# An attention and MoE layer on one core: SP's queue reordered, the second batch's projections two steps later, POOL's bias, the reciprocal and dense products moved

## The chip, the cores and the metric

One core of a Trainium2 chip runs the whole program. The metric is the device time of one execution in microseconds (us). A profile is one execution, recorded by the hardware; the other times are executions without it.

## What is computed

The reference is one transformer layer on 8 batches of 512 tokens of width 128, in float32. Modulated layer norm, then attention with 16 heads of depth 8 and low-rank projections, then a dense MLP (128 to 512 to 128, gelu), each with a gated residual; then a mixture of experts with one shared expert, 8 routed experts and the best two of them per token.

```python
Q = jnp.einsum('bsd,dhr,hre->bhse', x, q_U, q_V) + q_b[None, :, None, :]
scores = jnp.einsum('bhse,bhte->bhst', Q, K) * scale
scores = jnp.where(causal[None, None], scores, jnp.asarray(-1000000000.0, scores.dtype))
attn = jax.nn.softmax(scores, axis=-1)
ctx = jnp.einsum('bhst,bhtd->bhsd', attn, V)
h = hidden_states + ctx @ out_U @ out_V + out_b
hmid = jax.nn.gelu(x2 @ fc1_U @ fc1_V + fc1_b, approximate=True)
routed = jnp.einsum('teo,te->to', eo, comb)
return shared + routed.reshape(b, s, -1)
```

## The kernel before

The order of work is written by hand for each of the five engines. The attention stage goes in numbered steps n from -9 to 39, and each engine has a function `step(n)` that issues its share of step n: SP at line 661, POOL at 862, ACT at 1050, PE at 1364, DVE at 1737. One step treats one head group (4 heads of a batch); 8 batches of 4 groups make 32. In step n, PE does the S1 products (lines 1289, 1294) of group n + 3, from which DVE takes the row maxima (`take_max`, line 1735), the S2 products (1330, 1334) of group n, whose exponentials ACT takes (1007), and the contexts (1351) of group n - 1. S1 and S2 are the same scores, computed twice: the maximum has to be there before the exponential.

Scores have float32 accuracy out of bf16 products: ACT and POOL split q and k into three bf16 parts, SP stores them as stacks of six products to DRAM (`store_stack`, line 577: `q_d`, `k_d`) and loads them, by head group, into the layout that the products want (`load_stack`, line 595, into `arena`). A load group is four DMAs, for q and k of both halves of the heads. PE's S1 waits for its group's loads (line 1283). The negated maxima take the same way: POOL splits them (`split_max`, 846 to 860), PE transposes them (1308), ACT copies them out (1038), SP stores them (`store_max`, 620) and loads them as three more rows of the stack (`load_max`, 630).

A table of offsets (line 86) says in which step a batch's jobs stand: `batch_at(n, offset)` is the batch whose job with this offset falls into step n, a batch being four steps. T transposes the normalised tokens (PE 1229), Q and K are projections (1257, functions `project` and `project_v` with V at 1264), and PE's results wait in PSUM until ACT empties them (1016 to 1023). B is the output bias product (1223). So batch 1's T and Q stand in step -5, its stacks are loaded in steps -2 to 0.

After a batch's four contexts, SP stores the last (`store_ctx`, 638), loads the sums of its exponentials (646) and the contexts in another layout (`ctx_t`, 649) in step 6 of the batch; DVE takes the reciprocals (1758), SP stores and spreads them (656, 659: `rec_rows`), POOL multiplies (`ctx_n`, 878), and PE projects.

SP's part of a step, before, is in this order: loads of stacks, sums and contexts, store of the maxima, store of q and k, store of a context, load of the maxima, store and spread of the reciprocals. A queue issues in order; an instruction that waits for a semaphore holds up all behind it.

The dense stage is a loop on PE (lines 1498 to 1522) over batches with fc1 (1421), fc2 (1429), shared expert (1437, 1451), transposes (1460) and router (1470); after it 39 tiles of tokens go through the experts (1533, 1543).

Of the kernel before, what the change touches and what calls it, by code (L numbers as in the profile page):

```python
# [34 lines left out]
ALU = mybir.AluOpType  # L35
# [53 lines left out]
NORM_EARLY = 3  # L89
SMALL_STEP, BIAS_STEP, MOD_STEP = -7, -4, -2  # L90
# [32 lines left out]

def act_order():

    order = []
    for n in range(FIRST_STEP, LAST_STEP + 1):
        order.extend((name, batch_at(n, AT[name])) for name in "TQKVU" if batch_at(n, AT[name]) is not None)
    return order

def ring_order():
# [7 lines left out]
    def one(n, *names):  # L140
        for name in names:
            if batch_at(n, AT[name]) is not None:
                order.append((name, batch_at(n, AT[name])))

    for n in range(FIRST_STEP, LAST_STEP + 1):
        m = n + LAG
        if n == BIAS_STEP:
            order.append(("B", 0))
        units(m, 0, 1, 2, 3, 4, 5)
# [4 lines left out]
        one(n, *(name for name in "QKU" if not beside(name, batch_at(n, AT[name]))))  # L154
# [104 lines left out]
def adaln_block(nc, a, out):  # L259

    ctx = ExitStack()
    with ctx:
# [73 lines left out]
        def attend():  # L336
# [94 lines left out]
            def beside_until(n):  # L431
                return max([0] + [BY_ACT[one] + 1 for one in BESIDE if GROUPS * one[1] + AT[one[0]] < n])
# [121 lines left out]
            with nc.Block() as block:  # L554
                @block.sync
                def _(sp):
# [19 lines left out]

                    def store_stack(b, m):
# [7 lines left out]
                        if m == 0:  # L585
                            stored_q = q_stored if b == 0 else qk_stored
                            sp.dma_start(dst[:, 0:3], part[:, 0:3]).then_inc(stored_q, 16)
                            sp.dma_start(dst[:, 3:5], part[:, 0:2]).then_inc(stored_q, 16)
                            sp.dma_start(dst[:, 5:6], part[:, 0:1]).then_inc(stored_q, 16)
# [50 lines left out]
                    def load_ctx(b):  # L640
# [3 lines left out]
                        wait(sp, rec_ready, b)  # L644
                        cells = ctx_d[b % 2].rearrange("(j r) g s -> r j g s", j=JH)
                        sp.dma_start(sums[:], cells[DH].rearrange("j g s -> j (g s)").rearrange("j (c s) -> j c s", s=HEADS * S // P)).then_inc(sum_loaded, 16)
                        wait(sp, ctx_ready, b)
# [4 lines left out]
                    def move_rec(b):  # L652

                        wait(sp, rec_ready, b + 1)
                        wait(sp, rec_loaded, 16 * b)
                        sp.dma_start(rec_d.rearrange("h (c s) -> (h c) s", s=HEADS * S // P), recs[:]).then_inc(rec_stored, 16)
                        wait(sp, rec_stored, 16 * (b + 1))
                        wait(sp, ctx_ready, b)
                        sp.dma_start(rec_rows[:], rec_d.unsqueeze(1).to_broadcast([HEADS, DH, S])).then_inc(rec_loaded, 16)

                    def step(n):
                        for g, later in ((0, 0), (1, 0), (2, 1), (3, 2)):
                            b = batch_at(n, LOAD_AT + later)
                            if b is not None:
                                load_stack(b, g, "k" if b == 0 and g == 0 else "qk")
                        if batch_at(n, CTX_AT) is not None:
                            load_ctx(batch_at(n, CTX_AT))
                        if 0 <= n + LAG - 1 < NG:
                            store_max(n + LAG - 1)
                        if batch_at(n, K_OUT_AT - 1) is not None:  # L670
                            store_stack(batch_at(n, K_OUT_AT - 1), 0)
                        if batch_at(n, K_OUT_AT) is not None:
                            store_stack(batch_at(n, K_OUT_AT), 1)
# [1340 lines left out]
```

## Time and profile before

| what | us |
|---|---|
| three runs | 705.11, 706.01, 699.75 |
| their median | 705.11 |
| the profiled execution | 699.11 |
| its span | 697.4 |
| busy in it: PE, DVE, ACT, POOL | 598.3 (86%), 450.0 (65%), 407.7 (58%), 301.5 (43%) |

The span is the time from the first to the last instruction in the trace; the execution's own time has 1.7 us more. TensorE's granted clock, in the windows, is 1.00 at 2.4 GHz and 0.50 at 1.2 GHz; its mean over the span is 0.957.

### The profile page before, as it was taken

How to read it: one execution, taken by the hardware profiler on the slowest of the kernel's cores; microseconds unless marked ns; L12 is line 12 of the kernel's file. 1: busy time of each engine (PE TensorE's matmuls, PEld its weight loads, DVE VectorE, ACT ScalarE, POOL GpSimd, SP SyncE). 2: the span in 40 equal slices, each digit the busy share in tenths (PEclk: the TensorE clock that was granted, in tenths of full speed). 3: DMA queues.
4: the chain of work that ended last, by engine and by line, in shares of the span. 5: the costliest groups of instructions: out<-in, count | busy, mean ns of one | idle time of the engine just before them, and what ended most of it. 6: DMA issues, size and time to landing. Idle time of an engine off the chain costs nothing.

```text
span 697.4 us, 16609 instructions
## 1 busy us (share of the span) xinstructions
PE 598.3 (86%) x5841; PEld 394.5 (57%) x5841; DVE 450.0 (65%) x1346; ACT 407.7 (58%) x718; POOL 301.5 (43%) x478
## 2 busy tenths in 40 slices
PE   3788888888888888788858887999897999999997
PEld 2543434444344444344414575766666999999993
DVE  5758988888899977678812878777772222222227
ACT  0431778677677777567747564676434555555550
POOL 4232434243443606231313448666770545445452
PEclk9869899999999999989979998999999999999999
DMA  9652243443343433431642501211236777787869
GB/s 201 194 172 74 72 132 102 142 142 111 114 153 121 164 108 129 140 114 52 182 145 96 151 24 50 81 51 50 75 106 189 210 237 222 225 228 226 239 208 326
DMA packets 85842, 100.40 MB, mean 144 GB/s; under 512 B 13808, under 2 KB 67736, under 8 KB 85664
## 3 DMA queue, kind: packets, MB, share of 16 engines
q1 hardware_dynamic: 76608, 86.53, 41.4%
q0 software_dynamic: 4544, 9.45, 3.8%
q10 hardware_dynamic: 4608, 3.35, 1.9%
q8 instruction: 48, 0.79, 0.5%
q14 instruction: 34, 0.28, 0.1%
HBM read 59.89 MB, written 37.31 MB: 139 GB/s over the span
## 4 chain that ended last, share of the span: by engine, by line
PE 45%; DVE 12%; DMA 12%; issue 9%; SPq 9%; POOL 6%; ACT 6%; POOLq 0%; ACTq 0%; DVEq 0%
PE ps_r L1543 7%; PE ps_s L1533 7%; DVE row_max L1735 6%; PE ps_pv L1351 6%; PE ps_pv L1429 4%; DMA arena<-slots_d 3%; POOL slots_d L931 3%; DMA k_d<-arena_early 2%; PE ps_r L1289 2%; PE ps_r L1294 2%; PE ps_s L1437 2%; PE ps_s L1334 2%; SPq L612 2%; DMA ctx_t<-ctx_d 2%; DMA arena<-y_d 2%
## 5 line engine op out<-in xcount | busy, mean ns | idle before, releaser
L1735 DVE TENSOR_REDUCE row_max<-ps_r 128x1 f32<-128x384 f32 (+3 forms) x384 | 211.3, 594 | 40.5 <-PE ps_r L1294 37.5
L1007 ACT ACTIVATE arena<-ps_s 128x1024 f32<-128x1024 f32 (+1 forms) x192 | 168.4, 881 | 79.6 <-PE ps_s L1334 77.6
L977 POOL DMA_INDIRECT y_d<-arena,target x78 | 74.8, 959 | 86.4 <-DVE arena L1942 74.2
L1351 PE MATMUL ps_pv<-arena 128*32 128x512 f32 (+3 forms) x1024 | 93.7, 464 | 0.0
L1289 PEld LDWEIGHTS ps_r<-ident_h,later_q 64*128 64x128 bf16 x768 | 24.6, 94 | 116.5 <-DVE row_max L1735 78.9
L1938 DVE TENSOR_TENSOR arena<-ps_r,arena_early 128x256 f32<-128x256 f32 x39 | 16.5, 424 | 107.8 <-PE ps_r L1543 107.8
L1289 PE MATMUL ps_r<-ident_h,later_q 64*128 64x64 bf16 (+1 forms) x768 | 49.1, 205 | 39.7 <-DVE row_max L1735 39.3
L931 POOL DMA_INDIRECT slots_d<-arena,slots x64 | 65.7, 1026 | 18.2 <-issue 17.9
L1294 PE MATMUL ps_r<-arena 48*128 48x384 bf16 (+3 forms) x512 | 69.9, 305 | 0.0
L1334 PE MATMUL ps_s<-arena 51*128 51x256 bf16 (+3 forms) x512 | 69.6, 306 | 0.0
L1543 PEld LDWEIGHTS ps_r<-arena 128*128 128x128 f32 x480 | 58.2, 192 | 1.5
L1164 ACT ACTIVATE arena<-ps_s,arena 128x256 f32<-128x256 f32 x120 | 50.3, 470 | 14.0 <-PE ps_s L1533 13.2
L1543 PE MATMUL ps_r<-arena 128*128 128x128 f32 x480 | 58.3, 275 | 0.0
L1533 PE MATMUL ps_s<-arena 128*128 128x256 f32 x240 | 56.8, 379 | 0.0
L1330 PE MATMUL ps_s<-ident_h,later_k 64*128 64x64 bf16 (+1 forms) x768 | 48.5, 202 | 7.8 <-ACT max_rows L1038 6.7
L1330 PEld LDWEIGHTS ps_s<-ident_h,later_k 64*128 64x128 bf16 x768 | 35.3, 97 | 26.7 <-ACT arena L1007 13.2
L1533 PEld LDWEIGHTS ps_s<-arena 128*128 128x128 f32 x240 | 43.3, 190 | 4.6
L1351 PEld LDWEIGHTS ps_pv<-arena 128*32 128x32 f32 x1024 | 24.4, 112 | 29.4 <-issue 16.0
L1122 ACT ACTIVATE arena<-ps_s,cols 128x512 f32<-128x512 f32 x32 | 21.6, 685 | 31.6 <-PE ps_s L1437 31.0
L793 POOL TENSOR_TENSOR var_eps<-moments,ln_eps 128x4 f32<-128x4 f32 x24 | 4.9, 202 | 80.5 <-DVE moments L1559 80.5
L852 POOL TENSOR_SCALAR neg_part<-row_max 128x16 bf16<-128x16 f32 x32 | 8.2, 255 | 68.4 <-DVE row_max L1735 68.3
L878 POOL TENSOR_TENSOR ctx_n<-ctx_t,rec_rows 128x512 f32<-128x512 f32 x8 | 10.2, 1274 | 62.7 <-DMA rec_rows<-rec_d 62.7
(240 smaller groups left out, 1116.5 us busy)
## 6 DMA issues: line engine op xcount, KB each, us to landing
arena<-in_ew SPq DMA_DIRECT2D x30, 514.0 KB
ctx_d<-ctx_raw SPq DMA_DIRECT2D x32, 256.0 KB, 2.6
arena<-q_d SPq DMA_DIRECT2D x64, 96.0 KB, 2.7
arena<-k_d SPq DMA_DIRECT2D x64, 96.0 KB, 2.7
arena<-slots_d SPq DMA_DIRECT2D x39, 132.0 KB
arena_early<-in_ew SPq DMA_DIRECT2D x9, 514.0 KB
arena<-y_d SPq DMA_DIRECT2D x8, 512.0 KB, 6.4
q_d<-arena_early SPq DMA_DIRECT2D x8, 384.0 KB, 2.5
```

Source lines behind the costliest of these rows:

```text
L931: pool.indirect_dma_start(slots_d[:], bass.IndirectOffsetOnAxis(ap=slots[:, c, i:i + 1], axis=0), n3x[:, c, i, :], None).then_inc(scattere ...
L977: pool.indirect_dma_start(y_d[:], bass.IndirectOffsetOnAxis(ap=target[:, k, c:c + 1], axis=0), res[:, k, c, :], None).then_inc(put[k], 16)
L1007: act.activation(dst, src, ACT.Exp, scale=SCALE).then_inc(exp_done, 1)
L1164: act.activation(x_hidden[:, k, f], ps_s2[:, 2 * (k % 2) + f // 2, (f % 2) * SLOTS:(f % 2 + 1) * SLOTS], ACT.Relu, bias=x_w[k][:, FF + NF ...
L1289: pe.matmul(banks[half][:, :, at:at + HALF], stationary[whole], near, start=(at == keys - P), stop=False, skip_group_check=True)
L1294: mm = pe.matmul(banks[half][:, k, :], q_st[b % 2][rows, g, j // 2, i * P:(i + 1) * P], k_st[b % 2][rows, g, j // 2, 0:keys], start=False, ...
L1330: pe.matmul(banks[half][:, :, at:at + HALF], stationary[whole], near, start=(at == 0), stop=False, skip_group_check=True)
L1334: mm = pe.matmul(banks[j % 2][:, k // 2, :], k_st[b % 2][rows, g, j // 2, kt * P:(kt + 1) * P], q_st[b % 2][rows, g, j // 2, kt * P:S], st ...
L1351: mm = pe.matmul(ps_pv[32 * j:32 * j + 32, kt * P:S], v_sb[b % 2][:, kt, GROUPS * j + g, :], probs[:, p % 2, at:at + length], start=(kt == ...
L1533: mm = pe.matmul(ps_s2[:, 2 * (k % 2) + f // 2, (f % 2) * SLOTS:(f % 2 + 1) * SLOTS], x_w[k][:, f * P:(f + 1) * P], tok_t[:, k], start=Tru ...
L1543: mm = pe.matmul(ps_s1[:, k % 2, c * P:(c + 1) * P], x_hidden[:, k, f, c * P:(c + 1) * P], x_w[k][:, FF + f * D:FF + (f + 1) * D], start=( ...
L1735: dve.reduce_max(row_max[:, m % 2, js[0] % 2, j:j + len(js), i], src, AXIS.X).then_inc(max_taken, 1)
```

## The change

It has six parts.

1. `HELD = 2`: T, Q and K of batch 1, the store of its stacks and its loads come two steps later: T and Q in step -3, K in -2, its K store in -1, and its loads of group g in step g. Loads of all other batches now go one group a step, and in SP's step they stand behind the store of the maxima, a context's store and the K store, ahead of the load of the maxima. The store of q goes to the step's end.
2. The first batch's stacks are stored part by part as each of its three parts exists (`store_first_stacks`), in place of q first and k after it.
3. SP's step begins with the store of a context and, where they are due, the sums; the spread of the reciprocals and the contexts in their other layout come one step later, in that order.
4. DVE takes the reciprocals after unit 9 of its step in place of unit 10.
5. POOL adds the output bias in the third step of a batch, right behind `split_max`, in place of the fourth step's end (line 900); PE's bias product goes from step -4 to -3, behind the contexts.
6. In the dense loop PE gets 18 products of the identity with `w_fc1` (128 by 512) whose results nobody reads (`keep_busy`): two each at n = 2, 3, 4 behind the transposes, at n = 8, 9, 10 ahead of the counts, at n = 11, 12 ahead of the shared expert's second layer and ahead of the first tile.

SP's queue, step 1 (of batch 2 the K store; `max_d` the maxima, `q_d` and `k_d` the stacks), before:

```order
L620 DMA max_d<-max_rows 48x128
L591 DMA k_d<-arena_early 128x3x512
L592 DMA k_d<-arena_early 128x2x512
L593 DMA k_d<-arena_early 128x512
L630 DMA arena<-max_d 3x1024 x2
L609 DMA arena<-q_d 48x2x512
L612 DMA arena<-k_d 48x2x512
```

and after, where the loads are those of batch 1's group 1:

```order
L656 DMA max_d<-max_rows 48x128
L627 DMA k_d<-arena_early 128x3x512
L628 DMA k_d<-arena_early 128x2x512
L629 DMA k_d<-arena_early 128x512
L645 DMA arena<-q_d 48x2x512
L648 DMA arena<-k_d 48x2x512
L645 DMA arena<-q_d 48x2x512
L648 DMA arena<-k_d 48x2x512
L666 DMA arena<-max_d 3x1024 x2
```

The rows at the end of the first piece are the next step's loads, for batch 2; the load of the maxima now has a load group of the own step ahead of it.

SP's queue, the steps 6 and 7 of the first batch (`sums`, `recs` and `rec_rows` are the softmax's divisors, `ctx_t` its contexts), before:

```order
L646 DMA sums<-ctx_d 128x1x64
L649 DMA ctx_t<-ctx_d 32x1x512 x4
L620 DMA max_d<-max_rows 48x128
L638 DMA ctx_d<-ctx_raw 128x512
L630 DMA arena<-max_d 3x1024 x2
L656 DMA rec_d<-recs 128x64
L659 DMA rec_rows<-rec_d 128x1x512
```

and after:

```order
L674 DMA ctx_d<-ctx_raw 128x512
L682 DMA sums<-ctx_d 128x1x64
L656 DMA max_d<-max_rows 48x128
L688 DMA rec_d<-recs 128x64
L645 DMA arena<-q_d 48x2x512
L648 DMA arena<-k_d 48x2x512
L645 DMA arena<-q_d 48x2x512
L648 DMA arena<-k_d 48x2x512
L666 DMA arena<-max_d 3x1024 x2
L674 DMA ctx_d<-ctx_raw 128x512
L694 DMA rec_rows<-rec_d 128x1x512
L697 DMA ctx_t<-ctx_d 32x1x512 x4
```

The sums are now second in their step (two load groups stood ahead of them before), and the spread of the reciprocals is a step later with the contexts behind it.

PE at the change from the preparation to the first S1 products, before (`ps_s`, `ps_r`, `ps_pv` are PSUM banks, `w_qkv` weights):

```order
L1218 MATMUL ps_s<-arena 128x128 x4
L1229 MATMUL ps_r<-ident,arena_early 128x128 x4
L1257 MATMUL ps_s<-arena_early,w_qkv 128x256 x2
L1223 MATMUL ps_r<-w_out,arena 128x128
L1257 MATMUL ps_s<-arena_early,w_qkv 128x256 x2
L1271 MATMUL ps_pv<-later_q,ident_b 128x512 x2
L1289 MATMUL ps_r<-ident_h,later_q 128x2x64 x4
```

and after:

```order
L1259 MATMUL ps_s<-arena 128x128 x4
L1314 MATMUL ps_pv<-later_q,ident_b 128x512 x2
L1332 MATMUL ps_r<-ident_h,later_q 128x2x64 x4
L1337 MATMUL ps_r<-arena 128x128 x4
L1314 MATMUL ps_pv<-later_q,ident_b 128x512 x2
L1332 MATMUL ps_r<-ident_h,later_q 128x2x64 x4
L1337 MATMUL ps_r<-arena 128x256 x4
L1314 MATMUL ps_pv<-later_q,ident_b 128x512 x2
L1332 MATMUL ps_r<-ident_h,later_q 128x64 x4
L1337 MATMUL ps_r<-arena 128x384 x2
L1264 MATMUL ps_r<-w_out,arena 128x128
L1270 MATMUL ps_r<-ident,arena_early 128x128 x4
```

Transposes (line 1270 now), bias product and both projections of batch 1 left the stretch ahead of the first S1 and stand between S1 products of the first two steps.

The diff, cut to its core; in lines left out, `stack_at` takes the place of `batch_at` for T, Q and K on ACT, POOL and PE too, and `load_ctx` and `move_rec` are split into `load_sums`, `store_rec` and `load_rec_and_ctx`:

```diff
-NORM_EARLY = 3
-SMALL_STEP, BIAS_STEP, MOD_STEP = -7, -4, -2
+NORM_EARLY, BIAS_AT = 3, 2
+SMALL_STEP, BIAS_STEP, MOD_STEP = -7, -3, -2
+HELD = 2
...
+def stack_at(n, offset):
+
+
+    if n == GROUPS + offset + HELD:
+        return 1
+    b = batch_at(n, offset)
+    return None if b == 1 else b
...
+                    def store_first_stacks():
+
+                        q, k = (of[0].rearrange("k p s -> p k s") for of in (q_d, k_d))
+                        q_part, k_part = qk_part[:, 0], qk_part[:, 1]
+                        sp.wait_ge(act_emptied, BY_ACT["Q", 0] + 1)
+                        sp.dma_start(q[:, 5:6], q_part[:, 0:1]).then_inc(q_stored, 16)
+                        sp.wait_ge(act_emptied, BY_ACT["K", 0] + 1)
+                        sp.dma_start(k[:, 0:3], k_part[:, 0:1].to_broadcast([P, 3, S])).then_inc(qk_stored, 16)
+                        sp.wait_ge(qk_mid, 1)
+                        sp.dma_start(q[:, 3:5], q_part[:, 0:2]).then_inc(q_stored, 16)
+                        sp.wait_ge(qk_low, 1)
+                        sp.dma_start(q[:, 0:3], q_part[:, 0:3]).then_inc(q_stored, 16)
+                        sp.wait_ge(qk_mid, 2)
+                        sp.dma_start(k[:, 3:5], k_part[:, 1:2].to_broadcast([P, 2, S])).then_inc(qk_stored, 16)
+                        sp.wait_ge(qk_low, 2)
+                        sp.dma_start(k[:, 5:6], k_part[:, 2:3]).then_inc(qk_stored, 16)
...
                     def step(n):
-                        for g, later in ((0, 0), (1, 0), (2, 1), (3, 2)):
-                            b = batch_at(n, LOAD_AT + later)
+                        if 0 <= n - 2 < NG:
+                            store_ctx(n - 2)
+                        if batch_at(n, CTX_AT) is not None:
+                            load_sums(batch_at(n, CTX_AT))
+                        if batch_at(n, CTX_AT + 1) is not None:
+                            load_rec_and_ctx(batch_at(n, CTX_AT + 1))
+                        if 0 <= n + LAG - 1 < NG:
+                            store_max(n + LAG - 1)
+                        if batch_at(n, CTX_AT) is not None:
+                            store_rec(batch_at(n, CTX_AT))
+                        if stack_at(n, K_OUT_AT) == 0:
+                            store_first_stacks()
+                            load_stack(0, 0, "q")
+                        elif stack_at(n, K_OUT_AT) is not None:
+                            store_stack(stack_at(n, K_OUT_AT), 1)
+                        for g in range(GROUPS):
+                            b = stack_at(n, LOAD_AT + g)
                             if b is not None:
                                 load_stack(b, g, "k" if b == 0 and g == 0 else "qk")
-                        if batch_at(n, CTX_AT) is not None:
-                            load_ctx(batch_at(n, CTX_AT))
-                        if 0 <= n + LAG - 1 < NG:
-                            store_max(n + LAG - 1)
-                        if batch_at(n, K_OUT_AT - 1) is not None:
-                            store_stack(batch_at(n, K_OUT_AT - 1), 0)
-                        if batch_at(n, K_OUT_AT) is not None:
-                            store_stack(batch_at(n, K_OUT_AT), 1)
-                            if batch_at(n, K_OUT_AT) == 0:
-                                load_stack(0, 0, "q")
-                        if 0 <= n - 2 < NG:
-                            store_ctx(n - 2)
                         if 0 <= n + LAG - 1 < NG:
                             load_max(n + LAG - 1)
-                        if batch_at(n, CTX_AT) is not None:
-                            move_rec(batch_at(n, CTX_AT))
+                        if stack_at(n, K_OUT_AT - 1) not in (None, 0):
+                            store_stack(stack_at(n, K_OUT_AT - 1), 0)
...
+                        b = batch_at(n, BIAS_AT)
+                        if b is not None:
+                            if b == 0:
+                                pool.wait_ge(dve_emptied, BY_DVE["B", 0] + 1)
+                            pool.wait_ge(xn_ready, NT * (b + 1))
+                            hh = h_sb[:, NT * b:NT * (b + 1), :]
+                            pool.tensor_tensor(hh, hh, out_bias[:].unsqueeze(1).to_broadcast([P, NT, D]), ALU.add).then_inc(h_biased, 1)
+                        b = stack_at(n, K_AT)
...
-                        wait(pe, act_emptied, beside_until(n))
+                        held = BESIDE[:BESIDE.index((name, b))]
+                        if held:
+                            pe.wait_ge(act_emptied, BY_ACT[held[-1]] + 1)
...
-                        if n == BIAS_STEP:
-                            bias_product()
                         if m == 0:
-                            pe.wait_ge(small_copied, 4)
...
+                        if n == BIAS_STEP:
+                            bias_product()
+                        if stack_at(n, T_AT) is not None:
+                            transpose_x(stack_at(n, T_AT))
...
+                    def keep_busy(count, into):
+
+                        for k in range(count):
+                            pe.matmul(into, ident[:], w_fc1[:], start=True, stop=True)
+
                     tail = {0: range(MERGE, MERGE + 2), 1: range(MERGE + 2, MERGE + 4), 4: range(MERGE + 4, LAST_STEP + 1)}
                     for n in range(0, B + L2_LAG):
+                        if n >= B and n < B + 3:
+                            pe.wait_ge(n3t_out, n - 2)
+                            keep_busy(2, ps_s1[:, 0, :])
...
                             transpose_n3(n - 2)
+                        if n in (2, 3, 4):
+                            pe.wait_ge(summed, n)
+                            keep_busy(2, ps_pv[:])
+                        if n >= B + 3:
+                            keep_busy(2, ps_s1[:, 0, :])
...
                         if n - L2_LAG == B - 1:
+                            keep_busy(2, ps_s1[:, 0, :])
                             turn(0)
...
-                            if u == 10 and batch_at(n, CTX_AT) is not None:
+                            if u == 9 and batch_at(n, CTX_AT) is not None:
                                 b = batch_at(n, CTX_AT)
                                 dve.wait_ge(sum_loaded, 16 * (b + 1))
```

## Rows read from the trace of the kernel before

**Rows 1.** Windows, attention stage: us, each engine's busy time, granted clock, DMA share, GB/s

```profile
116.00:338.50 222.50, 188.46 (x2760) 93.11 (x2762) 182.88 (x436) 160.91 (x226) 82.08 (x172) 0.97 0.39 124
```

**Rows 2.** PE timeline, steps 1 to 5 begin: start, us, line, [idle before <-releaser]

```profile
79.71 0.29 PE L1289 MATMUL ps_r<-ident_h,later_q 64*128 64x128 bf16 x4 [0.64 <-DVE row_max L1735]
88.65 0.29 PE L1289 MATMUL ps_r<-ident_h,later_q 64*128 64x128 bf16 x4 [0.65 <-DVE row_max L1735]
97.50 0.29 PE L1289 MATMUL ps_r<-ident_h,later_q 64*128 64x128 bf16 x4 [0.90 <-DVE row_max L1735]
107.04 0.29 PE L1289 MATMUL ps_r<-ident_h,later_q 64*128 64x128 bf16 x4 [0.65 <-DVE row_max L1735]
116.00 0.29 PE L1289 MATMUL ps_r<-ident_h,later_q 64*128 64x128 bf16 x4 [0.64 <-DVE row_max L1735]
```

**Rows 3.** Timeline of SP's queue, steps 1 and 3

```profile
86.08 0.31 SPq L620 DMA_DIRECT2D max_d<-max_rows  x1
88.03 0.68 SPq L630 DMA_DIRECT2D arena<-max_d  x2
106.47 0.54 SPq L609 DMA_DIRECT2D arena<-q_d  x1
108.34 0.60 SPq L612 DMA_DIRECT2D arena<-k_d  x1
```

**Rows 4.** DMA issues, loads of stacks: count, KB each, median us from issue to landing

```profile
arena<-k_d SPq DMA_DIRECT2D x64, 96.0 KB, 2.7
```

**Rows 5.** Timelines of SP, DVE and PE around two late reciprocals

```profile
172.04 0.57 SPq L646 DMA_DIRECT2D sums<-ctx_d  x1
172.31 0.29 PE L1289 MATMUL ps_r<-ident_h,later_q 64*128 64x128 bf16 x4 [0.65 <-DVE row_max L1735]
174.92 0.55 DVE L1758 RECIPROCAL recs<-sums 128x64 f32<-128x64 f32 x1 [2.76 <-DMA sums<-ctx_d]
176.49 0.29 PE L1289 MATMUL ps_r<-ident_h,later_q 64*128 64x128 bf16 x4 [2.51 <-DVE row_max L1735]
185.99 0.29 PE L1289 MATMUL ps_r<-ident_h,later_q 64*128 64x128 bf16 x4 [0.65 <-DVE row_max L1735]
293.81 0.40 PE L1289 MATMUL ps_r<-ident_h,later_q 64*128 64x128 bf16 x4 [2.96 <-DVE row_max L1735]
```

**Rows 6.** Timelines of POOL and PE, the output bias and a wait for the split

```profile
146.62 1.28 POOL L900 TENSOR_TENSOR h_sb<-h_sb,out_bias 128x512 f32<-128x512 f32 x1
266.96 0.24 PE L1308 MATMUL ps_s<-ident_b,neg_part 128*48 128x128 bf16 x1 [1.36 <-POOL neg_part L860]
```

**Rows 7.** Timelines of SP and PE ahead of the first S1 products

```profile
34.35 1.18 SPq L612 DMA_DIRECT2D arena<-k_d  x2
36.59 1.11 PE L1229 MATMUL ps_r<-ident,arena_early 128*128 128x128 f32 x4
40.54 0.63 PE L1223 MATMUL ps_r<-w_out,arena 128*128 128x128 f32 x2
42.19 2.05 PE L1257 MATMUL ps_s<-arena_early,w_qkv 128*128 128x256 f32 x4 [1.02 <-ACT arena_early L1023]
45.03 0.40 PE L1289 MATMUL ps_r<-ident_h,later_q 64*128 64x128 bf16 x4
```

**Rows 8.** Windows with a low granted clock, columns as in rows 1

```profile
133.00:136.20 3.20, 3.05 (x26) 0.95 (x28) 2.23 (x7) 1.17 (x2) 1.62 (x5) 0.50 0.26 77
177.40:180.60 3.20, 3.20 (x32) 0.98 (x29) 2.54 (x6) 1.75 (x2) 0.25 (x1) 0.50 0.10 37
402.60:405.80 3.20, 3.20 (x17) 3.20 (x17) 2.31 (x12) 1.34 (x8) 1.41 (x3) 0.50 0.00 0
```

**Rows 9.** Timeline of SP's queue, the last batch's context loads

```profile
379.07 2.58 SPq L649 DMA_DIRECT2D ctx_t<-ctx_d  x4
```

**Rows 10.** Timeline of PE, two of the fc2 products of the dense stage

```profile
401.34 5.45 PE L1429 MATMUL ps_pv<-w_fc,arena 128*128 128x128 f32 x32
414.40 3.82 PE L1429 MATMUL ps_pv<-w_fc,arena 128*128 128x128 f32 x32
```

More of the change, by code:

```diff
@@ L121, in beside, with one_at, step_of @@
     return b is not None and (name == "V" or name in "QK" and b > 0 or name == "U" and GROUPS * b + AFTER_T_AT < NG)
+def one_at(n, name):
+    return (stack_at if name in "TQK" else batch_at)(n, AT[name])
+def step_of(name, b):
+    return GROUPS * b + AT[name] + (HELD if b == 1 and name in "TQK" else 0)
 def act_order():
@@ L127, in act_order @@
     for n in range(FIRST_STEP, LAST_STEP + 1):
-        order.extend((name, batch_at(n, AT[name])) for name in "TQKVU" if batch_at(n, AT[name]) is not None)
+        order.extend((name, one_at(n, name)) for name in "TQKVU" if one_at(n, name) is not None)
     return order
@@ L141, in one @@
         for name in names:
-            if batch_at(n, AT[name]) is not None:
-                order.append((name, batch_at(n, AT[name])))
+            if one_at(n, name) is not None:
+                order.append((name, one_at(n, name)))
     for n in range(FIRST_STEP, LAST_STEP + 1):
         m = n + LAG
+        units(m, 0, 1, 2, 3, 4, 5)
         if n == BIAS_STEP:
             order.append(("B", 0))
-        units(m, 0, 1, 2, 3, 4, 5)
         one(n, "T")
@@ L153, in ring_order @@
         units(m, 8, 9)
-        one(n, *(name for name in "QKU" if not beside(name, batch_at(n, AT[name]))))
+        one(n, *(name for name in "QKU" if not beside(name, one_at(n, name))))
         units(m, 10, 11)
@@ L431, in beside_until @@
             def beside_until(n):
-                return max([0] + [BY_ACT[one] + 1 for one in BESIDE if GROUPS * one[1] + AT[one[0]] < n])
+                return max([0] + [BY_ACT[one] + 1 for one in BESIDE if step_of(*one) < n])
             def max_turned():
@@ L585, in store_stack @@
                         if m == 0:
[L586 to L589, printed above, removed]
+                            sp.dma_start(dst[:, 0:3], part[:, 0:3]).then_inc(qk_stored, 16)
+                            sp.dma_start(dst[:, 3:5], part[:, 0:2]).then_inc(qk_stored, 16)
+                            sp.dma_start(dst[:, 5:6], part[:, 0:1]).then_inc(qk_stored, 16)
                         else:
@@ L1082, in step @@
                             exp_unit(n, 5)
-                        if batch_at(n, Q_AT) is not None:
-                            empty_qk(batch_at(n, Q_AT), 0)
+                        if stack_at(n, Q_AT) is not None:
+                            empty_qk(stack_at(n, Q_AT), 0)
                         if b is not None:
@@ L1738, in step @@
                         m = n + LAG
[L1739 to L1742 removed]
                         for u in range(NS1):
+                            if u == 6 and n == BIAS_STEP:
+                                dve.wait_ge(small_done, 2)
+                                dve.wait_ge(small_loaded, 16 * SMALL)
+                                dve.tensor_tensor(out_bias[:], ring("B", 0)[:, 0:D], out_b_all, ALU.add).then_inc(dve_emptied, 1)
                             if 0 <= m < NG:
```

59 lines of the change are left out of this document (23 added, 36 removed).

## The prediction

> **What bounds the kernel now.** I read the stages by their windows first, then the step starts on TensorE, then the queue of SyncE inside a step, then the single waits that make a step long. In the attention stage TensorE is busy 188 us of 222.5 and VectorE 183 [rows 1]: neither has room, and there is no single bound to take away. A step begins with the S1 products of a head group, and its length is the distance of two such starts: 8.94, 8.85, 9.54 and 8.96 us for steps 1 to 4 [rows 2]; step 3 is the longer one because transposes and a query projection stand in it. So each microsecond that TensorE stands still in a step moves all later steps. The reader is to see in the SP rows that the store of the row maxima, in step 1, is issued at 86.08, 6.37 us into the step [rows 3]: it waits for work from the middle of the step, and whatever stands behind it on that queue starts in the last third of the step. That is the place on which this change turns.
>
> **The new wait (adds).** The second batch's stacks are now loaded in steps 0 to 3, one head group each, behind the store of the maxima, and S1 needs each of them at the start of the very next step; before, they were there long ahead. Four loads take 1.87 us from the first issue to the last [rows 3], and one lands 2.7 us after its issue [rows 4]. So group 0 is there at 6.37 + 0.31 + 1.87 + 2.7 = 11.25 us after the start of step 0, and a step with a key projection lasts 8.96 (step 4, the like of step 0): TensorE waits 2.3 us. In step 1 the key store of the third batch stands ahead of the loads; from the end of the maxima's store to the next load of that queue it takes 1.64 (86.39 to 88.03, [rows 3]): 12.89 against 8.94, a wait of 3.95. In step 2 a load group of the third batch is ahead instead, 2.47 long (106.47 to the end of the last, 108.94): 13.72 against 8.85, 4.9. In step 3 too, and the transposes that stand ahead of the maxima in TensorE (1.11 at half clock, 0.55 at full [rows 7]) shift the store: 14.27 against 9.54, 4.7. Sum 15.8 us. Nothing hides it: behind the waiting S1 product stand all other products of the step, and VectorE, ScalarE and the contexts wait for those. Bounds: 0, if loads reach TensorE before the step's own end, and 20, if each of the four waits is as long as the longest.
>
> **Its price in clock.** A wait has cost more than itself: in the step that starts at 172.31 TensorE waited 2.51, and the step took 13.68 where its like takes 9.54 [rows 2, 5], which is 4.14 more. The difference of 1.6 is work at the lower clock: 177.4 to 180.6 has a granted clock of 0.50, the 1.2 GHz level [rows 8]. Three of the four new waits are longer than 2.51; I take 1.6 for each, 4.8. Bounds: 0 and twice that.
>
> The Trainium skill (TensorE: Matmul & The Clock Gate, Part 1: The HAM clock gate) says that the array falls back to its cold level after it has been idle through a whole stretch of its own counting. The trace here does not bear this out alone: 133.0 to 136.2 has 0.50 too, with TensorE busy 3.05 of 3.20 us [rows 8]. By the rule alone the shortest wait would cost no clock and the longer ones might; without this term the sum would be 702.0.
>
> **The start (removes and adds).** The transposes and both projections of the second batch leave the stretch ahead of the first S1, which now starts at 45.03. The last two of its first loads are issued from 34.35 to 35.53, and one lands 2.7 after its issue, so the second of them near 37.65; TensorE is free by then, so the first S1 can start 7.4 us earlier [rows 4, 7]. The same work comes back inside steps -3 and -2, at full clock: 0.55 transposes, 1.03 for each of two projections (2.05 now, at half clock), 0.3 bias product, and V, which stands in the same buffer behind the query projection and waits as the key projection did from 40.54 to 42.19, 1.65 [rows 7]. Half clock on a part of it, taken as 0.5. Together 5.1, so -2.3. Bounds: -5 (VectorE's own pace hides the projections) and -0.5.
>
> **What goes in the steady steps.** The reciprocal has to wait for the sums, which SP issues at 172.04 behind that step's loads, and they come at 174.92; TensorE stood 2.51 at 176.49 and, in another batch, 2.96 at 293.81 [rows 5]. These cost 4.1 and, with the same 1.6, 4.6. In the new order the sums stand first in SP's step behind one store. SP reaches it after the previous step's maxima, key store and load group: 6.37 + 0.31 + 1.64 + 2.47 + 0.7 is 11.5, minus 8.94 and with half a microsecond for that store some 3.0 us into the step. They land 2.9 later, at 5.9. The reciprocal, after unit 10, was due at 174.92 - 2.76 = 172.16, just ahead of the next step's start at 172.31 and so 8.8 into its own; after unit 9 a twelfth of a step earlier, 8.1. So 2.2 us of margin, and both stalls go. POOL: the bias add of 1.28 that stood ahead of the split of the maxima moves behind it, and the wait of 1.36 on that split goes [rows 6]. Together -10.1. Bounds: -1.4 (both stalls stay) and -14 (smaller waits of the same kind go as well). What is late next: the normalised context, whose parts are loaded a step later, and which then stands directly ahead of a split; no step of the sum rests on it.
>
> **The hand-over to the dense stage.** For the last batch nothing covers the chain. The four context loads (2.58 us, at 379.07) were issued long before the reciprocal came back; now they stand behind it [rows 9]. Up to 2 us later, half of it on the path: +1.0. Bounds 0 and 2.6.
>
> **The dense stage.** Eighteen products that compute nothing fill TensorE's waits. fc2's 32 products take 3.82 us at full clock and 5.45 where the clock had dropped, and 402.6 to 405.8 shows 0.50 [rows 8, 10]. One such drop avoided is 1.6; I take -1.5 for the whole. The fillers themselves (32 of the 128-wide in 3.82 make 0.12 each, so a 512-wide one is some 0.48 by this estimate) stand in waits for VectorE and ScalarE. Bounds: 0, where the clock falls all the same, and -3.3, two drops avoided; +2 if the fillers end later than the waits. The expert tiles behind it have no changed instruction.
>
> **Sum**, against the profiled execution of 699.11 us (span 697.4 and 1.7 around it): -2.3 + 15.8 + 4.8 - 10.1 + 1.0 - 1.5 = +7.7, so **706.8 us**. The three runs shown lie at 699.75, 705.11 and 706.01; the profile is 0.9% below their median. I don't add the whole difference to the median: runs that are longer most likely hold more late sums, as the waits at 176 and 293 show, and the change takes these away. Against 705.11 it is +0.2%; 1% of the median, 7.05 us, is about what a measurement of this kernel can tell from no change.
>
> **Rivals.**
> First, the stacks come in time. For it: the steps' lengths are set by VectorE as well as TensorE [rows 1], and a stalled step lets SP catch up with its queue. Against it: SP's store of the maxima follows TensorE in the same step, so a stall shifts it too. With no new wait at all 15.8 + 4.8 go, 686.2; with half of it 696.5. Chance 0.25.
> Second, slower: the sums stay late. Place: SP's queue between the steps 5 and 6 of a batch, where the key store and a load group now stand in one step. It decides from the point where the sums are issued later than 8.1 - 2.9 = 5.2 us into the step, 2.2 later than I work out; one key store that makes the loads behind it wait for its landing does that. Then 4.1 + 4.6 are not gained: 715.5. Chance 0.18.
> Third, the clock takes twice what I count behind the four waits: +4.8, 711.6, and with no gain in the dense stage 713.1. For it: the step at 172.31 shows that a wait is paid for again behind it. Against it: of that step's 13.68 us only some three show the low clock [rows 5, 8]. Chance 0.13.
> That the fillers do not hold the clock (708.3) is within the forecast.
>
> **How the numbers follow.** Forecast 0.44, within 1% of the median (698.1 to 712.2); faster by over 1% 0.25, from the first rival; slower by over 1% 0.31, from the second and third. The range of 8 in 10 runs from 693, between half and all of the first rival, to 716, the second. The forecast's own range is 700 to 712.
>
> **What would show each step.** After the change: TensorE waits of 2 to 5 us at the start of steps 1 to 4, put down to the loads of q and k stacks, and none if I am wrong; a low granted clock behind them; the first S1 near 37.7; no wait of VectorE ahead of the reciprocals and none of TensorE for POOL's split; the last normalised context some 2 us later after its reciprocal; fc2 at 3.8 in place of 5.45. If the steps 1 to 4 are 9 us long, the largest term is wrong and the kernel is faster; if a reciprocal still waits 2 us, the second rival holds.

## The result and the profile after

The changed kernel takes 714.48 us (median of 10 runs, 712.05 to 718.04), the kernel before 704.08 (10 runs, 697.03 to 707.51): a ratio of 1.0167, interval 1.0127 to 1.0208. It is slower by 1.7%. A ratio here leaves out executions more than 1.5% above the fastest of their kernel, so it can differ a little from that of the medians. The prediction was 706.8, no change, with 0.31 on slower; the time lies inside its range of 693 to 716, and outside its likeliest case.

The profiled executions are 699.11 and 711.72 us, 12.6 apart. Where the 12.6 came up is read by cutting both spans at the same places of the program: the first S1 product, the starts of step 0, of step 5 and of step 28 (the last with S1). Windows of the kernel before, columns as in rows 1:

```profile
45.03:69.50 24.47, 20.62 (x173) 8.11 (x173) 20.35 (x44) 4.32 (x8) 5.97 (x15) 0.95 0.37 116
69.50:116.00 46.50, 38.76 (x558) 19.37 (x559) 41.58 (x105) 34.03 (x49) 17.63 (x39) 0.93 0.29 92
116.00:338.39 222.39, 188.35 (x2756) 93.00 (x2757) 182.77 (x436) 160.91 (x226) 81.97 (x172) 0.97 0.39 124
338.39:697.40 359.01, 321.84 (x2213) 253.36 (x2213) 178.62 (x652) 194.34 (x418) 179.58 (x220) 0.97 0.53 160
```

and of the changed kernel:

```profile
37.50:67.79 30.29, 24.91 (x187) 10.92 (x187) 22.33 (x55) 7.45 (x13) 8.03 (x16) 0.89 0.29 91
67.79:139.04 71.25, 47.34 (x557) 21.46 (x558) 41.99 (x105) 34.93 (x50) 17.50 (x39) 0.74 0.22 71
139.04:351.13 212.09, 183.84 (x2755) 91.71 (x2756) 182.42 (x436) 161.13 (x226) 81.38 (x171) 0.99 0.41 132
351.13:710.00 358.87, 333.14 (x2249) 256.06 (x2249) 178.77 (x652) 194.12 (x418) 180.57 (x220) 0.99 0.54 160
```

The first S1 starts 7.5 us earlier and step 0 only 1.7: -1.7. Steps 0 to 4 take 71.25 in place of 46.50: +24.75, with the same products (558 and 557), for which TensorE is busy 47.34 in place of 38.76, and a mean clock of 0.74. Steps 5 to 27 take 10.3 less. From step 28 to the end nothing changes (-0.1), though the clock is higher there. The sum is 12.6.

The waits of TensorE at the starts of steps 1 to 4 in the changed kernel (line 1332 is 1289 of before), which answer to rows 2:

```profile
79.94 0.40 PE L1332 MATMUL ps_r<-ident_h,later_q 64*128 64x128 bf16 x4 [2.07 <-DMA arena<-k_d]
95.28 0.40 PE L1332 MATMUL ps_r<-ident_h,later_q 64*128 64x128 bf16 x4 [4.68 <-DMA arena<-k_d]
111.06 0.40 PE L1332 MATMUL ps_r<-ident_h,later_q 64*128 64x128 bf16 x4 [6.25 <-DMA arena<-k_d]
127.71 0.40 PE L1332 MATMUL ps_r<-ident_h,later_q 64*128 64x128 bf16 x4 [5.59 <-DMA arena<-k_d]
```

and SP's queue in step 1, which answers to rows 3:

```profile
88.68 0.32 SPq L656 DMA_DIRECT2D max_d<-max_rows  x1
89.05 0.41 SPq L627 DMA_DIRECT2D k_d<-arena_early  x1
...
90.66 0.55 SPq L645 DMA_DIRECT2D arena<-q_d  x1
...
92.53 0.60 SPq L648 DMA_DIRECT2D arena<-k_d  x1
```

The last load is issued at 92.53 and TensorE goes on at 95.28, 2.75 later: a landing. The store of the maxima stands 8.74 us behind the step's start (79.94), not 6.37, because the step's first half runs at half clock. Windows of the wait at 95.28 and of the time behind two of the waits:

```profile
92.00:95.40 3.40, 0.12 (x4) 0.13 (x6) 0.00 (x0) 0.00 (x0) 2.20 (x6) 0.50 0.63 190
95.40:99.40 4.00, 4.00 (x40) 1.47 (x42) 1.77 (x6) 1.12 (x2) 0.00 (x0) 0.57 0.04 14
127.80:132.00 4.20, 4.20 (x40) 1.49 (x44) 1.64 (x5) 1.02 (x1) 0.00 (x0) 0.50 0.06 21
```

TensorE is busy for the whole of the 4 us behind the wait, at the 1.2 GHz level. The low clock delays the maxima and with them the loads, but it delays the end of the step's own products by as much: in step 1 TensorE begins to wait 10.66 us into the step, where before it did 8.29 us into it, and the store of the maxima is as much later, 2.37. So the waits do not grow by the clock; each step behind a wait does.

### The profile page after: what moved, and what is told of

It is laid out like the page before. It is cut to its first block, busy times and chain, and to the rows that moved or that the text cites. A ratio compares the mean times of both kernels' runs of the same rounds, so it can differ in the third digit from the quotient of the medians.

```text
span 710.0 us, 16682 instructions
## 1 busy us (share of the span) xinstructions
PE 612.6 (86%) x5877; PEld 396.9 (56%) x5877; DVE 447.7 (63%) x1346; ACT 408.0 (57%) x718; POOL 301.7 (42%) x478
## 4 chain that ended last, share of the span: by engine, by line
PE 50%; DVE 15%; DMA 10%; issue 9%; SPq 7%; ACT 5%; POOL 3%; ACTq 0%; POOLq 0%; DVEq 0%
PE ps_pv L1394 8%; PE ps_s L1589 7%; PE ps_r L1599 7%; DVE row_max L1791 7%; PE ps_r L1332 3%; PE ps_s L1479 3%; PE ps_r L1337 3%; DMA arena<-slots_d 3%; PE ps_s L1377 2%; PE ps_pv L1471 2%; DMA rec_rows<-rec_d 2%; PE ps_r L1493 2%; DMA arena<-y_d 2%; SPq L645 2%; DMA arena<-k_d 2%
## 5 line engine op out<-in xcount | busy, mean ns | idle before, releaser
L1394 PE MATMUL ps_pv<-arena 128*32 128x512 f32 (+3 forms) x1024 | 95.9, 472 | 0.0
```

The costliest lines, as they stand in the source:

```text
L1394: mm = pe.matmul(ps_pv[32 * j:32 * j + 32, kt * P:S], v_sb[b % 2][:, kt, GROUPS * j + g, :], probs[:, p % 2, at:at + length], start=(kt == ...
```

## The experiments

"e1" below is the changed kernel with the loads first; several others are edits of it. All ratios are to the kernel before, run on the same chip.

**1. The second batch's loads first.**

```diff
                     def step(n):
+                        for g in range(GROUPS):
+                            if stack_at(n, LOAD_AT + g) == 1:
+                                load_stack(1, g)
                         if 0 <= n - 2 < NG:
                             store_ctx(n - 2)
...
-                            if b is not None:
+                            if b not in (None, 1):
                                 load_stack(b, g, "k" if b == 0 and g == 0 else "qk")
```

> The changed kernel with one edit: the second batch's four load groups are issued at the beginning of SP's steps 0 to 3, ahead of the context's and the maxima's stores; all else as changed. Theory A (the loads stand behind the store of the maxima, so PE waits 15.8 us at the starts of steps 1 to 4, and half clock behind the waits costs 9 more): these four waits vanish, steps 0 to 3 last 9 to 10 us each, and the kernel takes 25 us less than the changed one, about 690. Rival B (moving the projections two steps later costs by itself, the loads' place being a small part): 700 to 712. Rival C (the waits come back as other waits, since the key store of the second batch lands too late for its first load): about 700, with one wait left at step 1.

Measured: 691.24 us, ratio 0.9773 (0.9743 to 0.9803), 23 us below the changed kernel by the medians. Windows of it, from the same cuts:

```profile
38.31:68.86 30.55, 25.20 (x188) 10.92 (x188) 22.31 (x55) 7.42 (x13) 8.05 (x16) 1.00 0.28 90
68.86:117.38 48.52, 40.56 (x557) 19.88 (x558) 41.62 (x105) 34.53 (x50) 17.66 (x39) 0.89 0.33 105
117.38:331.57 214.19, 186.49 (x2755) 92.23 (x2756) 182.58 (x436) 161.28 (x226) 82.04 (x172) 0.98 0.39 131
```

Steps 0 to 4 take 48.52 in place of 71.25. Theory A holds, B and C fall: the place of four load groups in one queue is the whole loss.

**2. The second batch not held.** `HELD = 0` in place of 2.

> The changed kernel with HELD = 0: the second batch's projections, stores and loads stand where they stood before; all else as changed. Theory A: the waits at steps 1 to 4 and their half clock go (-25 us), the start gives back the 1.7 us that the delay brought, 691 to 692. Rival B (the other parts are no gain either): about 704, the time of before.

Measured: 693.42 us, ratio 0.9809 (0.9764 to 0.9854). As theory A has it, within 2 us; the two steps' delay of the projections is worth about what e1 has over this kernel, 2.2 us, which these intervals can't tell from nothing.

**3. Products in the waits.**

```diff
+                            if u == 0 and b == 1:
+                                spare = bank("S", NS1 * m)
+                                for k in range((4, 8, 9, 9)[g]):
+                                    pe.matmul(spare, ident[:], w_fc1[:], start=True, stop=True)
                             if u == 0:
                                 pe.wait_ge(st_loaded[g], 64 * (b + 1))
```

> The changed kernel with 4, 8, 9 and 9 products more on PE (identity by w_fc1, result overwritten) ahead of the waits for the second batch's stacks in steps 1 to 4; the waits stay. Theory A: half clock behind the waits is a cost of its own (9 us: 6.7 in steps 0 to 3, 2.3 in step 4), and products in the waits keep the clock, so 704 to 708. Rival (the steps are long for the waits alone, and the low clock costs nothing that SP's loads don't cost anyway): 713 to 716.

Measured: 711.51 us, ratio 1.0111 (1.0076 to 1.0147): neither. One such product takes 0.92 us (four in 3.70), not the 0.48 that I had estimated from the 128-wide ones: such a product leaves two records in the trace (x8 for four), and 0.48 is the time of one record. They ran on behind the landing. Hence a second run with (2, 4, 5, 5):

> As the run with filled waits, with half as many products (2, 4, 5 and 5): there one such product took 0.92 us, not the 0.48 it was counted at, and the last of them ended up to 2.4 us after the loads had landed, which hid the answer. Theory A: the clock stays at 1.00 in steps 0 to 4, these last about 11.3, 12.9, 13.8, 14.3 and 9.0 us (61 against 71.3 in the changed kernel), and the kernel takes 704 to 707. Rival (the low clock costs nothing by itself): 713 to 716.

Measured: 704.40 us, ratio 1.0056 (1.0019 to 1.0094). Its windows, steps 0 to 4 and step 4 alone:

```profile
67.93:130.95 63.02, 53.69 (x589) 25.17 (x590) 41.70 (x105) 34.72 (x50) 17.49 (x39) 0.95 0.25 80
122.00:131.00 9.00, 7.88 (x119) 3.81 (x121) 7.26 (x20) 6.50 (x10) 1.99 (x3) 1.00 0.10 30
```

63.0 us against 71.25 for the same steps with the same loads behind the same store. Useless products, put where TensorE would stand still, give back 8 of the 25 us in the profile, and about as much by the ratios (1.0056 for 1.0167). From the end of a step's own products to the next S1, products and wait together, it is 4.85, 6.33 and 5.65 us at the starts of steps 2 to 4, as long as the waits of the changed kernel (4.68, 6.25, 5.59), while steps 1 to 4 are 2.3, 1.6, 2.2 and 2.4 us shorter. So the low clock is a cost of its own, and the waits, which it does not lengthen, are the rest.

**4. Without the 18 products in the dense stage.** `range(0)` in `keep_busy`.

> The changed kernel without its 18 products that nobody reads (the waits ahead of them stay). Theory A: they keep the clock up in the dense stage and are worth 1.5 us, 714.5 to 717. Rival: the dense stage is held by VectorE and POOL, they are worth nothing, 714; or they stand in the way, 712 to 713.

Measured: 714.02 us, ratio 1.0137 (1.0110 to 1.0165): no difference. Rows of fc2, with the products:

```profile
412.67 1.88 PE L1543 MATMUL ps_pv<-w_fc,ident 128*128 128x512 f32 x4
...
415.96 3.82 PE L1471 MATMUL ps_pv<-w_fc,arena 128*128 128x128 f32 x32
...
427.40 3.82 PE L1471 MATMUL ps_pv<-w_fc,arena 128*128 128x128 f32 x32
```

and without:

```profile
415.55 5.45 PE L1471 MATMUL ps_pv<-w_fc,arena 128*128 128x128 f32 x32
...
428.61 5.45 PE L1471 MATMUL ps_pv<-w_fc,arena 128*128 128x128 f32 x32
```

They do what they are for: these two fc2, of the third and the fourth batch, take 3.82 with them and 5.45 without, and from the third fc1 to the eighth it is 73.8 us with them (408.19 to 482.03) and 77.2 without (407.77 to 485.00). But one pair of them takes 1.88 itself, more than the 1.6 that a drop costs, and six of the nine pairs stand behind the eighth fc1. There the lead is lost, as the next section tells.

**5. SP's order, or the number of loads ahead?** e1 still had the gain of the steps 5 to 27. The new order of SP's step was to be its cause. First e1 with the old order, but one load group a step (loads, sums, contexts, store of the maxima, q, k, context, load of the maxima, reciprocals; reciprocal after unit 10):

```diff
                     def step(n):
+                        for g in range(GROUPS):
+                            b = stack_at(n, LOAD_AT + g)
+                            if b is not None:
+                                load_stack(b, g, "k" if b == 0 and g == 0 else "qk")
+                        if batch_at(n, CTX_AT) is not None:
+                            load_sums(batch_at(n, CTX_AT))
+                            load_contexts(batch_at(n, CTX_AT))
+                        if 0 <= n + LAG - 1 < NG:
+                            store_max(n + LAG - 1)
...
+                        if batch_at(n, CTX_AT) is not None:
+                            store_rec(batch_at(n, CTX_AT))
+                            load_rec(batch_at(n, CTX_AT))
```

> The kernel with the second batch's loads first, and in it SP's step in the order of before (loads of all batches, sums and contexts, store of the maxima, q, k, context, load of the maxima, reciprocals' store and spread in one step) with the reciprocal after unit 10; loads stay one group a step. Theory A (the sums stand behind loads that wait for a key store, which made two reciprocals late and cost 8.7 us): 696 to 701 with PE waits of 2 to 3 us in one or more of the steps after a key store. Rival (one load group a step in place of two ahead of the sums is enough): 690 to 693, no such wait.

Measured: 685.31 us, ratio 0.9722 (0.9662 to 0.9782), and in a second measurement 684.47, ratio 0.9776 (0.9721 to 0.9831). Of the second was expected:

> The kernel of the old queue once more, with more rounds: 685 was the lowest median so far. It should be 2.4 to 2.9% below the kernel before.

It is the fastest of all, 2.2 to 2.8% below the kernel before, and theory A falls: with the old order no reciprocal makes TensorE wait. The rival's 690 to 693 was too slow as well. Its window of the steps 5 to 27:

```profile
118.21:326.75 208.54, 182.01 (x2756) 91.31 (x2757) 182.57 (x436) 160.96 (x226) 83.65 (x173) 1.00 0.42 134
```

208.5 against 214.2 in e1. The second theory (D) was then put to the kernel before, with one edit:

```diff
-                        for g, later in ((0, 0), (1, 0), (2, 1), (3, 2)):
-                            b = batch_at(n, LOAD_AT + later)
+                        for g in range(GROUPS):
+                            b = batch_at(n, LOAD_AT + g)
```

> The kernel before with one edit: the loads of stacks go one head group a step, at their old place at the step's beginning; all else as before. Theory D (formed on the run with the old queue: what freed the reciprocals is that one load group stands ahead of the sums in place of two, 2.5 us less, and not the new order of SP's step): the two late reciprocals are gone, 0.8 to 1.6% below the kernel before, 694 to 698. Theory A (the order does it): no faster than before by more than 0.5%.

Measured: 694.08 us, ratio 0.9881 (0.9828 to 0.9934): this one edit alone brings 8 us by the medians. Its profiled execution, 695.65, is only 3.5 below that of before. The window of its steps 5 to 27:

```profile
117.35:337.07 219.72, 186.61 (x2755) 92.38 (x2756) 187.09 (x436) 161.61 (x226) 83.16 (x173) 0.98 0.39 127
```

and a row of VectorE in them:

```profile
184.00 2.29 DVE L1582 SCALAR_TENSOR_TENSOR h_sb<-arena_early,rstd 128x128 f32<-128x128 f32 x2
```

No reciprocal waits for its sums in these steps, so the shorter queue frees them. But the steps take only 2.7 us less than before (222.39), because other waits have come up: three for VectorE (1.77, 2.26 and 2.40 us, each behind a row like the one shown, which the last section explains) and two for POOL's split (1.20 and 1.24). And the reverse, e1 with the loads two groups, one, one again:

> The kernel with the second batch's loads first, and in it the other batches' loads two groups in their first step again, then one, one, at the new place in SP's step. Theory A (the order, with the sums ahead of everything, is enough by itself): no reciprocal waits, 690 to 692. Theory D: the step's queue is 2.5 us longer in the step after a key store, and with it what follows a batch's sums; late maxima or contexts, 693 to 698.

Measured: 708.35 us, ratio 1.0111 (1.0073 to 1.0150), 17 us above e1 and more than D had. No reciprocal waits for its sums in the steps 5 to 27 here either: the new order frees them by itself, and this part of theory A holds. But the new order needs the spread loads for another reason: without them PE waits for POOL's split in the steps 12, 16, 20 and 24 (four such rows, 3.10, 2.22, 2.34 and 2.56; the first and the last):

```profile
190.49 0.24 PE L1354 MATMUL ps_s<-ident_b,neg_part 128*48 128x128 bf16 x1 [3.10 <-POOL neg_part L905]
...
313.42 0.24 PE L1354 MATMUL ps_s<-ident_b,neg_part 128*48 128x128 bf16 x1 [2.56 <-POOL neg_part L905]
```

In its trace the reciprocals' spread and the contexts stand behind a step's two load groups, the normalised context (POOL, 1.27 us) comes at 186.44, 3.9 us into the step, and the split waits behind it; in e1 it starts 0.8 us into the step.

**6. POOL's bias back.** In e1 the bias add stands at the fourth step's end again, behind the context.

> The kernel with the second batch's loads first, and in it POOL's output bias at the end of a batch's fourth step again, behind the normalised context and ahead of the next split. Theory A: PE waits for the split again, 1 to 2 us in all; 692 to 694. Rival (the context is now multiplied a step later, away from the bias, so nothing waits): 691.

Measured: 699.92 us (12 runs, 692.55 to 705.12), ratio 0.9973 (0.9936 to 1.0010). Its profiled run is its fastest, and in it PE waits for the split 1.03, 0.89, 1.00 and 2.02 us, 4.9 in all. So the move of the bias counts, by more than expected, where the context comes late; that the median is 8.7 above e1 and the waits of the profile only some 4 is not explained by what was profiled.

**7. Whole stacks.** In e1, the first batch's q and k stored whole.

> The kernel with the second batch's loads first, and in it the first batch's stacks stored whole as before, q and then k, each when its last part exists. Theory A (TensorE's own work ends just ahead of the first S1, at 37.5, and the landing of whole stacks I counted at 37.65 too): no change, 691. Rival (the parts bring the stacks earlier by a microsecond): 692.

Measured: 691.15 us, ratio 0.9830 (0.9776 to 0.9884): no change. The first S1 starts at 37.42 there; storing by parts is worth nothing.

**8. The fastest kernel without the fillers.**

> The old queue's kernel without the 18 products that nobody reads. On the changed kernel they made no difference (714.0 without). Theory A as corrected (the clock they keep up isn't on the path that sets the end): within 0.4% of the run with them. Rival (they show only where the attention stage isn't what varies): 2 to 4 us slower without.

Measured: 691.93 us, ratio 0.9857 (0.9801 to 0.9913), 7.5 us slower than with them: theory A as corrected misses, and the rival's 2 to 4 us is too little. But the difference doesn't show in the dense stage: from step 28 to the end it takes 358.4 us, and with the fillers 359.8 and 355.2 in two profiles, on either side of it. It stands in the steps 5 to 27, which hold none of the fillers (215.1 against 208.5 and 210.9), and there in a clash that is told in the last section. What moves the timing of the attention stage here and not there, when the instructions are the same, stays open. It need not be the missing products: of the two profiles of the kernel with them, one has a weaker clash of this kind (TensorE waits 1.37 us at 143.79), the other none.

## Why the prediction was right or wrong

**The new wait: right, its sum in part by luck.** Net of the waits of 0.64 to 0.90 that stood at these places before [rows 2], the four are 1.4, 4.0, 5.4 and 4.9, together 15.75; the prediction had 2.3, 3.95, 4.9 and 4.7, together 15.8. SP's queue order and one landing time were enough to work them out. But the first was 0.9 too long, because step 0 was taken at 8.96 us like step 4 and takes 10.21 in the kernel before (69.50 to 79.71), and the third and fourth were 0.7 too short. And the store of the maxima was not 6.37 us into its step but 6.73 in step 0 and 8.74, 8.21 and 9.12 in steps 1 to 3; those waits came out because the low clock moved the end of the step's own products as well.

**Its price in clock: the term that was mis-sized.** 24.75 - 15.75 leaves 9.0 where 4.8 stood. I priced three waits by a step with one wait in its middle [rows 5], at 1.6 each. Here all four steps behind the waits, the one behind the shortest too, ran at half clock for some 4 to 5 us from their start. Net of the waits, steps 1 to 4 are 2.4, 1.6, 2.2 and 2.4 us longer than before and step 0 is 0.5 longer: four prices of 2.1 where three of 1.6 were counted. The upper bound, twice 4.8, held it. The rule of the Trainium skill that was weighed (TensorE: Matmul & The Clock Gate, Part 1: The HAM clock gate), a fall after idling, agrees with this trace behind the three long waits (0.50 in the window of the second wait, 0.57 behind it and 0.50 behind the fourth; 0.51 from 111.00 to 116.00, behind the third). Behind the shortest, 80.00 to 84.00 has 0.50 as well, but there the clock had been down since 72 us, ahead of the wait, as it was in the kernel before (0.50 in 72 to 78), so this wait says nothing for the rule or against it. Taking less for this term on the rule's account would have been the worse choice.

**The start: right**, -1.7 for -2.3, with the first S1 at 37.50 for 37.65. Storing by parts was rightly given nothing.

**The steady steps: the size right, the reason only a part.** -10.3 for -10.1, and both reciprocal stalls are gone: steps 11 and 23, which held them, took 13.68 and 13.73 us and take 9.54 and 8.20, 9.7 of the 10.3. The step of the prediction "in the new order the sums stand first in SP's step ... and both stalls go" holds as far as it goes, since e12 shows the new order freeing the reciprocals alone. What I had not counted is the length of the queue, one load group in place of two in the step after a key store: it frees them alone too, in the old order (e7, e11). And neither alone brings the 10: e12 takes 228.93 us in these steps and e11 219.72, because waits for POOL's split and for VectorE come up in their place. That the changed kernel has no wait above 1.05 us there stood in no term of my sum beyond the 1.4 for the bias; the bias's move is one cause (e9), the rest is not separated. The margin that I worked out for the new order, 2.2 us, is small in the trace: the second batch's sums are issued at 191.14, 4.8 us into their step where I had 3.0, and the reciprocal starts at 194.25, 3.11 later, with a landing of 2.9 between. What I named as late next, the normalised context ahead of a split, is what e12 and e9 show: 3.1 us and 2.0 us at the worst.

**The hand-over: the delay right in kind, its price too low.** From the issue of the spread to the last normalised context it was 3.3 us (387.03 to 390.33) and is 7.15 (398.73 to 405.88), more than the 2 that I gave it. It is on the path: TensorE now waits for the last context ahead of its output product, where before it did not:

```profile
407.19 1.16 PE L1404 MATMUL ps_r<-w_out,ctx_n 128*128 128x128 f32 x8 [1.68 <-POOL ctx_n L927]
```

The third fc1 starts 10.9 us behind the second in place of 8.9, so the delay costs 2.0 there, twice the +1.0, inside the bound of 2.6. In the fastest kernel, with the old order, it is 8.9 again.

**The dense stage: 0 for -1.5 with the hand-over in it, by terms that cancel.** The clock came up as worked out, and it was worth more than I took: from the third fc1 to the eighth it is 73.8 us in place of 77.0, 3.2 less, about the bound for two drops avoided, and e4 has 77.2. Counted from the start of step 28, the eighth fc1 comes 2.3 earlier than before (130.90 for 133.22). But the first product of the expert tiles comes only 0.1 earlier (194.63 for 194.76). Between them stand six pairs of the fillers, and the chain that ended last goes through five of them, 1.72 us each, where before it went through POOL's stores of the tokens for the tiles. SP's first load of these tokens is issued 1.0 earlier. So the fillers' own time, 0.92 counted at 0.48, most likely took back a part, but how much is not separated.

**The sum.** +7.7 predicted from profile to profile, +12.6 measured: of the 4.9 between them 4.2 is the clock, 0.6 the start, 0.4 the hand-over and the dense stage together, less 0.2 of the steady steps. The medians are 10.4 apart. My choice to add little of the gap between the profile and the median of before was half right: the changed kernel's median is 2.8 above its profile, that of before 5.0.

**The rivals.** The first, stacks in time, is what e1 makes of the change (691, for 686 worked out). The second, late sums, did not come, though the point from which it decides was 5.2 us into the step and the latest sums of these steps were issued at 4.8. The third, twice the clock, is the case that came, at 9.0 of its 9.6.

## What to carry to other kernels

A load that moves behind a store in an in-order queue waits for what the store waits for: work out when the store is issued in its step, add what stands between, the issues and one landing, and compare that with the step's length. Where a wait recurs each step and the clock drops behind it, price that as a term of its own: here it was some 2.1 us for each of four waits of 2.1 to 6.3. And when a gain comes out as large as forecast, try its supposed cause alone, and without it: here the order of the queue and its length each freed the late reciprocals, and each alone let other waits up that ate most of the gain or more.

## What the runs showed of the hardware that was not expected

```profile
180.67 0.60 DVE L1642 SCALAR_TENSOR_TENSOR h_sb<-arena_early,rstd 128x128 f32<-128x128 f32 x2
...
183.16 1.28 POOL L931 TENSOR_TENSOR ctx_n<-ctx_t,rec_rows 128x512 f32<-128x512 f32 x1 [8.10 <-DMA rec_rows<-rec_d]
```

and the same place in the kernel without fillers, where the reciprocals' spread landed some 2.6 us earlier in the step:

```profile
180.35 2.61 DVE L1642 SCALAR_TENSOR_TENSOR h_sb<-arena_early,rstd 128x128 f32<-128x128 f32 x2
...
180.28 1.26 POOL L931 TENSOR_TENSOR ctx_n<-ctx_t,rec_rows 128x512 f32<-128x512 f32 x1 [5.53 <-DMA rec_rows<-rec_d]
181.50 1.31 POOL L946 TENSOR_TENSOR h_sb<-h_sb,fc_bias 128x512 f32<-128x512 f32 x1
```

The two DVE operations take as long as the two POOL operations that started just ahead of them, TensorE then waits 2.58 us for DVE's next maxima; the step takes 11.48 in place of 9.55 and the one behind it 10.97 in place of 9.82. With a second such clash (2.51) that is 6.4 us, nearly all of the 6.6 by which the steps 5 to 27 of these two profiles differ. The kernel before with spread loads only (e11) has three such clashes. The Trainium skill (SBUF — State Buffer, Who interferes with whom) says that a DVE instruction with two SBUF inputs and a GpSimd instruction that reads SBUF exclude each other, and that the one that comes later waits for all of the other; the rows above agree. So an earlier transfer made the kernel slower, by where it let POOL start.
